# A shifted-window transformer block: attention scores from three products of float16 halves

**Profiler page.** The page is one execution under the profiler, slowest core; times in us unless marked ns, Lnnn a source line. Parts: engine busy times, 40 slices in busy tenths (PEclk is TensorE's granted clock), DMA queues, the critical chain, the costliest instruction groups (busy, mean ns, idle before and its releaser), DMA issues.

```text
span 434.3 us, 10958 instructions; the slowest of 8 cores (419.3 to 434.3 us)
## 1 busy us (share of the span) xinstructions
PE 407.6 (94%) x3952; PEld 273.1 (63%) x3952; DVE 280.9 (65%) x784; ACT 264.2 (61%) x551; POOL 278.3 (64%) x347
## 2 busy tenths in 40 slices
PE   4959789987999999999999999998999999999996
PEld 1828749845846656865675658664677647665543
DVE  3783786698776942898379926974288926763601
ACT  0313442447487887469844896478747597469390
POOL 4928357255748999394894995554836658619581
PEclk9589585798999999999999999999989999999999
DMA  7940100010001110102001300030000110010011
GB/s 189 323 166 10 47 2 3 2 56 2 2 2 58 57 57 2 51 34 86 2 2 58 113 2 2 2 112 3 2 2 2 58 57 2 1 58 2 8 49 57
DMA packets 5508, 18.87 MB, mean 43 GB/s; under 512 B 704, under 2 KB 2112, under 8 KB 5456
## 3 DMA queue, kind: packets, MB, share of 16 engines
q1 hardware_dynamic: 4496, 14.15, 9.8%
q10 hardware_dynamic: 960, 4.02, 3.0%
HBM read 13.35 MB, written 4.82 MB: 42 GB/s over the span
## 4 chain that ended last, share of the span: by engine, by line
PE 75%; DVE 12%; POOL 5%; issue 4%; DMA 2%; ACT 1%; SPq 0%; DVEq 0%; ACTq 0%; POOLq 0%
PE ps L565 25%; PE ps L674 11%; PE ps L783 11%; PE ps L561 7%; PE ps L726 5%; PE ps L573 5%; PE ps L708 4%; PE ps L615 3%; DMA stage_b<-in_w_b 2%; POOL h_lo L1300 2%; DVE stats L1032 2%; DVE bias L1012 2%; DVE xn L1111 1%; DVE xna_lo L1116 1%; PE ps L604 1%
## 5 line engine op out<-in xcount | busy, mean ns | idle before, releaser
L1300 POOL TENSOR_TENSOR h_lo<-gelu,h_hi 128x392 f16<-128x392 f32 x96 | 88.7, 929 | 40.0 <-ACT h_hi L931 38.1
L1307 POOL TENSOR_TENSOR logits<-logits,row_max 128x392 f32<-128x392 f32 x48 | 39.7, 842 | 46.0 <-DVE row_max L1177 45.8
L931 ACT ACTIVATE gelu<-ps,bias 128x392 f32<-128x392 f32 x96 | 60.9, 634 | 8.5 <-PE ps L565 8.5
L931 ACT ACTIVATE h_hi<-ps,bias 128x392 f16<-128x392 f32 x96 | 61.4, 640 | 0.0
L674 PE MATMUL ps<-k_all,q_heads 64*128 64x49 f32 x768 | 55.6, 297 | 4.9 <-issue 2.5
L674 PEld LDWEIGHTS ps<-k_all,q_heads 64*128 64x128 f32 x768 | 52.7, 212 | 9.6 <-issue 8.5
L1316 POOL TENSOR_TENSOR probs<-expd,row_inv 128x392 f32<-128x392 f32 x48 | 39.6, 844 | 24.5 <-DVE row_inv L1190 24.5
L783 PE MATMUL ps<-h_hi,w_hi 128*128 128x392 f16 (+1 forms) x192 | 47.9, 332 | 1.3 <-POOL h_lo L1300 0.8
L783 PE MATMUL ps<-h_hi,w_lo 128*128 128x392 f16 (+1 forms) x192 | 47.5, 329 | 0.0
L783 PE MATMUL ps<-h_lo,w_hi 128*128 128x392 f16 (+1 forms) x192 | 47.5, 329 | 0.0
L1251 POOL TENSOR_TENSOR rstd<-var,power_sb 98x4 f32<-98x4 f32 (+1 forms) x24 | 29.4, 1224 | 28.3 <-DVE less L1043 28.2
(11 more groups left out here) (141 smaller groups left out, 947.6 us busy)
## 6 DMA issues: line engine op xcount, KB each, us to landing
xs<-in_x_win SPq DMA_DIRECT2D x8, 588.0 KB, 4.1
out_dram<-xs SPq DMA_DIRECT2D x7, 588.0 KB, 3.1
xtok<-in_x_tok ACTq DMA_DIRECT2D x6, 588.0 KB
xtok<-in_x_tok SPq DMA_DIRECT2D x2, 588.0 KB
score_bias<-in_mask SPq DMA_DIRECT2D x3, 392.0 KB, 10.9
out_dram<-xs SPq DMA_DIRECT2D x3, 196.0 KB, 1.9
stage<-in_w_fc SPq DMA_DIRECT2D x1, 576.0 KB, 14.7
stage_a<-in_w_a SPq DMA_DIRECT2D x1, 480.0 KB, 11.0
```

Of the source, the lines that this page charges most:

```text
L931: act.activation(tile, bank("f", i, m)[:, 0:T], ACT.Gelu, bias=bias[:, BF1 + j:BF1 + j + 1], scale=1.0 / W_SCALE).then_inc(done, 1)
L1300: pool.tensor_tensor(h_lo[par][:, j, :], gelu[:, i % HT, :], h_hi[par][:, j, :], ALU.subtract).then_inc(low_done, 1)
L1307: pool.tensor_tensor(rows, rows, row_max[:, n, :].unsqueeze(2) .to_broadcast([128, NW, N]), ALU.subtract).then_inc(s_shifted, 1)
```

**Old kernel.**

- span of the slowest core: 434.3 us (all cores 419.3 to 434.3 us)
- TensorE matmul busy: 407.6 us, 94%
- TensorE weight load busy: 273.1 us, 63%
- VectorE busy: 280.9 us, 65%
- ScalarE busy: 264.2 us, 61%
- GpSimd busy: 278.3 us, 64%
- chain that ended last: PE 75%, DVE 12%, POOL 5%, issue 4%, DMA 2%, ACT 1%
- granted TensorE clock in 40 slices, tenths: 9589585798999999999999999999999989999999

**Reference program.**

```python
x = transpose(x, (0, 2, 3, 1)); shortcut = x
xw = windows_7x7(roll(layernorm(x) * g1 + b1, (-3, -3)))        # -1, 49, 192
q, k, v = split_heads(xw @ qkv_w.T + qkv_b)                     # 6 heads of 32
attn = einsum('bnhd,bmhd->bhnm', q * 32 ** -0.5, k)             # the scores, 49 x 49
attn = softmax(attn + rpb + mask)
out = einsum('bhnm,bmhd->bnhd', attn, v) @ proj_w.T + proj_b
x = shortcut + roll(unwindow(out), (3, 3))
h = gelu((layernorm(x) * g2 + b2) @ fc1_w.T + fc1_b)            # 768 wide
x = x + h @ fc2_w.T + fc2_b
```

**Change tried.** The scores become three products of float16 halves (queries high with keys high, high with low, low with high), added up in PSUM. ScalarE writes the high half of each query and key tile, VectorE the low half, and then VectorE makes the masked copies of both query halves, two instructions for each of three tiles. The values stay float32 matmuls. All priorities and the counts of spare PSUM banks in the planner's tables are set anew.

```diff
-TURN_START = (168787, 248487, 153786, 249204, 389275, 369241, 467239, 471120)
+TURN_START = (-21842, -14802, -293, 77570, 248490, 353944, 527368, 673025)
...
-    "queries_act": ("act", 2, 940, -91138), "queries_dve": ("dve", 1, 1080, 302278),
-    "keys_act": ("act", 1, 470, 603506), "keys_dve": ("dve", 2, 540, 58431),
...
+    "queries_keys_hi": ("act", 4, 470, -592490), "queries_keys_lo": ("dve", 4, 540, 259560),
+    "queries_keys_45_hi": ("act", 2, 470, -15575), "queries_keys_45_lo": ("dve", 2, 540, -438629),
+    "spread_queries": ("dve", 3, 900, 354031),
...
     "scores": lambda s, i: [("scores", i - 1, s)] if i % 2 else
-                           [("queries_act", 0, s), ("keys_dve", 0, s)] if i == 0 else
-                           [("queries_act", 1, s), ("queries_dve", 0, s), ("keys_act", 0, s),
-                            ("keys_dve", 1, s)],
+                           [("spread_queries", min(i, 2), s), ("queries_keys_lo", 2 if i == 0 else 3, s)]
+                           + [("queries_keys_45_lo", 1, s)] * (i > 0),
...
-SPARE = {"nt": 2, "qk": 1, "ql": 2, "v": 1, "o": 3, "pj": 2, "yt": 3, "ny": 3, "f": 3}
+SPARE = {"nt": 3, "qk": 3, "ql": 1, "v": 3, "s": 2, "pt": 1, "o": 2, "yt": 2, "ny": 3, "f": 1, "r": 2}
...
-        q_heads = [sb(f"q_heads{i}", [128, NW, 2, NP]) for i in range(3)]
-        k_all = [sb(f"k_all{i}", [128, T]) for i in range(3)]
+        q_full = [sb(f"q_full{i}", [128, 2, T], f16) for i in range(3)]
+        q_heads = [sb(f"q_heads{i}", [128, 2, NW, 2, NP], f16) for i in range(3)]
+        k_hi, k_lo = ([sb(f"{n}{i}", [128, T], f16) for i in range(3)] for n in ("k_hi", "k_lo"))
...
-                queries = q_heads[tile][r, w].rearrange("p a n -> p (a n)")
+                q_part, k = ((0, k_hi), (0, k_lo), (1, k_hi))[product]
+                queries = q_heads[tile][r, q_part, w].rearrange("p a n -> p (a n)")
                 return nc.tensor.matmul(bank("s", n, t)[:, win], queries,
-                                        k_all[tile][r, win], start=True, stop=True,
+                                        k[tile][r, win], start=product == 0, stop=product == 2,
                                         skip_group_check=True)
...
-                    one = window_scores(t, first, w)
-                    two = window_scores(t, second, w)
+                    for product in range(3):
+                        one = window_scores(t, first, w, product)
+                        two = window_scores(t, second, w, product)
...
+            def queries_keys_hi(t, i):
+
+                act.wait_ge(qk_full, 4 * t + i + 1)
...
+                act.activation(k_hi[i % 2][:, :] if i // 2 else q_full[i % 2][:, 0, :],
+                               bank("qk", i, t)[:, 0:T], ID,
+                               bias=bias[:, BQ + i // 2:BQ + i // 2 + 1]).then_inc(qk_hi, 1)
...
+            def queries_keys_lo(t, i):
+                dve.wait_ge(qk_hi, 4 * t + i + 1)
+                halves_of(i % 2, i // 2, bank("qk", i, t), BQ + i // 2).then_inc(qk_lo, 1)
...
+                return dve.scalar_tensor_tensor(lo, src[:, 0:T], bias[:, col:col + 1], hi, ALU.add,
+                                                ALU.subtract)
+
+            def spread_queries(t, tile):
...
                 wait(dve, s_full, 2 * PH * t)
                 for half in range(2):
...
+                    last = dve.tensor_scalar(
+                        q_heads[tile][:, :, :, half, 0:N].rearrange("p a w n -> p (a w) n"),
+                        q_full[tile][:, :, :].rearrange("p a (w n) -> p (a w) n", n=N),
+                        vec[:, HEAD_MASK + half:HEAD_MASK + half + 1], None, ALU.mult)
+                last.then_inc(q_spread, 1)
```

More of the change, by code:

```diff
@@ L60 @@
 LOOKAHEAD = 0.00106
-TURN_START = (168787, 248487, 153786, 249204, 389275, 369241, 467239, 471120)
+TURN_START = (-21842, -14802, -293, 77570, 248490, 353944, 527368, 673025)
 STEPS = {
[L65 to L70, removed]
-    "queries_act": ("act", 2, 940, -91138), "queries_dve": ("dve", 1, 1080, 302278),
-    "keys_act": ("act", 1, 470, 603506), "keys_dve": ("dve", 2, 540, 58431),
[L73 to L84, removed]
[4 rows of a table removed]
-    "hidden": ("pe", HT, 1660, -737623), "activate": ("act", 12, 942, 93481),
-    "hidden_lo": ("pool", 12, 890, -555606), "add_fc2_bias": ("pool", 2, 1200, 164761),
-    "contract": ("pe", 3 * HT, 500, -80496), "contracted": ("dve", 3, 480, 376760),
@@ new lines @@
+    "statistics_1": ("dve", 4, 520, 925749), "deviation_1": ("dve", 1, 900, -1598784),
+    "inverse_1": ("pool", 1, 1300, 452912),
+    "normalise_1": ("pool", 4, 970, -824298),
+    "to_channels_1": ("pe", 3, 340, -225078),
+    "normed_hi_1": ("act", 3, 380, 289813), "normed_lo_1": ("dve", 3, 480, -234696),
+    "queries_keys": ("pe", 2, 1660, -472006), "queries_keys_45": ("pe", 2, 930, 52837),
+    "queries_keys_hi": ("act", 4, 470, -592490), "queries_keys_lo": ("dve", 4, 540, 259560),
+    "queries_keys_45_hi": ("act", 2, 470, -15575), "queries_keys_45_lo": ("dve", 2, 540, -438629),
@@ new lines @@
+    "spread_queries": ("dve", 3, 900, 354031),
+    "values": ("pe", 2, 1640, -278351), "values_act": ("act", 2, 380, -238395),
+    "values_dve": ("dve", 2, 460, 320259),
+    "scores": ("pe", 6, 640, -142849), "biased": ("dve", 6, 480, -66619),
+    "row_maxima": ("dve", 6, 480, -92693), "subtract_max": ("pool", 6, 800, 28689),
+    "exponent": ("act", 6, 420, -119487), "row_sums": ("dve", 6, 480, -227219),
+    "inverse_sums": ("dve", 6, 120, -236174), "normalise": ("pool", 6, 800, -1150732),
@@ new lines @@
+    "turn_probs": ("pe", 8, 290, -465226), "probs_first": ("act", 8, 420, -129123),
+    "probs_second": ("dve", 8, 480, 145641),
+    "attend": ("pe", 8, 500, -381288), "attended_hi": ("act", 2, 940, -123581),
+    "attended_lo": ("dve", 2, 1080, 204788),
+    "project": ("pe", 2, 1700, -504431), "shortcut": ("pool", 2, 1200, -506733),
+    "projected": ("dve", 3, 480, -132478),
[4 rows of a table added]
+    "hidden": ("pe", HT, 1660, -110138), "activate": ("act", 12, 942, 287705),
+    "hidden_lo": ("pool", 12, 890, -511531), "add_fc2_bias": ("pool", 2, 1200, -1183879),
@@ L92 @@
+    "contract": ("pe", 3 * HT, 500, 257062), "contracted": ("dve", 3, 480, -205984),
 }
@@ L102 @@
 SETUP = {("normalise_1", NPAIR - 1, 0): 2200, ("normalise_1", 1, 0): 5900,
-         ("to_channels_1", 2, 0): 1500, ("queries_act", 1, 0): 2200, ("scores", 1, 0): 2600,
+         ("to_channels_1", 2, 0): 1500, ("queries_keys_45_hi", 1, 0): 2200, ("scores", 1, 0): 2600,
          ("biased", 2, 0): 300, ("row_maxima", 1, 0): 2500, ("exponent", 1, 0): 1000,
@@ L123 @@
     "queries_keys_45": lambda s, i: [("normed_lo_1", 2, s), ("scores", 5, s - 1)],
[L124 to L127, removed]
+    "queries_keys_hi": lambda s, i: [("queries_keys", i // 2, s), ("scores", 5, s - 1)],
+    "queries_keys_lo": lambda s, i: [("queries_keys_hi", i, s)],
+    "queries_keys_45_hi": lambda s, i: [("queries_keys_45", i, s), ("scores", 5, s - 1)],
+    "queries_keys_45_lo": lambda s, i: [("queries_keys_45_hi", i, s)],
+    "spread_queries": lambda s, i: [("queries_keys_45_lo", 0, s) if i == 2 else
+                                    ("queries_keys_lo", i, s), ("scores", 5, s - 1)],
     "values": lambda s, i: [("normed_lo_1", 2, s), ("attend", 2 * NPAIR - 1, s - 1)],
@@ L185 @@
 READS = {"normed_lo_1": lambda i: [("nt", i)],
-         "queries_act": lambda i: [(("qk", "ql")[i], 0)], "queries_dve": lambda i: [("qk", 1)],
-         "keys_act": lambda i: [("qk", 3)], "keys_dve": lambda i: [(("qk", 2), ("ql", 1))[i]],
+         "queries_keys_lo": lambda i: [("qk", i)], "queries_keys_45_lo": lambda i: [("ql", i)],
          "values_act": lambda i: [("v", 2 * i)], "values_dve": lambda i: [("v", 2 * i + 1)],
@@ L328, in swin_block @@
         bias = sb("bias", [128, BF1 + HT])
-        q_bias = sb("q_bias", [128, 2, BQ45 + 1])
         rpb_sb = sb("rpb_sb", [128, PH * N])
@@ L381, in swin_block @@
         qkv_hi, fc1_hi, fc2_hi = sem("qkv_hi"), sem("fc1_hi"), sem("fc2_hi")
-        qkv_ready, bias_ready, q_bias_ready = sem("qkv_ready"), sem("bias_ready"), sem("q_bias_ready")
+        qkv_ready, bias_ready = sem("qkv_ready"), sem("bias_ready")
         fc1_ready, fc2_ready = sem("fc1_ready"), sem("fc2_ready")
@@ L401, in swin_block @@
         qk_full = sem("qk_full")
-        ql_full = sem("ql_full")
-        q_by_act, q_by_dve = sem("q_by_act"), sem("q_by_dve")
-        k_by_act, k_by_dve = sem("k_by_act"), sem("k_by_dve")
+        qk_hi, qk_lo = sem("qk_hi"), sem("qk_lo")
+        ql_full, ql_hi, ql_lo = sem("ql_full"), sem("ql_hi"), sem("ql_lo")
+        q_spread = sem("q_spread")
         v_full = sem("v_full")
@@ L441, in emptied @@
             if kind == "qk":
-                return [((q_by_act, 2, 1), (q_by_dve, 1, 1), (k_by_dve, 2, 1), (k_by_act, 1, 1))[i]]
+                return [(qk_hi, 4, i + 1), (qk_lo, 4, i + 1)]
             if kind == "ql":
-                return [((q_by_act, 2, 2), (k_by_dve, 2, 2))[i]]
```

(70 more changed lines are left out.)

**Predicted.** The prediction took TensorE to bound the kernel: 432.2 us less about 10 for faster scores, plus 3 for idle TensorE, gives 425 us, 8 times in 10 between 412 and 440 us.

**Effect.** Faster: a run takes 0.57% less time than it did.

The changed kernel takes 428.7 us (median of 20 runs, 425.98 to 463.66) against 431.75 us (20 runs of the kernel before beside it): the ratio is 0.9943, with a 95% interval of 0.9916 to 0.9969. It is faster, by 0.3 to 0.8%, where 7 us or 1.7% had been forecast. The profiled execution took 429.36 us. In some executions the cores of a die were granted a lower clock and took longer, so the ratios and their intervals leave these out, while the medians in us are of all executions.

The account below looks back on a forecast made before the run.

Parts of the forecast that it names:

- TensorE bounds the kernel, so its time comes through almost whole.: Whole kernel: TensorE is busy 407.6 of 434.3 us, so score time saved there arrives almost whole unless another engine interferes.
- The scores go at the pace of the weight loads, and a float16 product needs half of 53 ns, 27 to 31 ns.: TensorE's scores: loads set the pace; a window falls from 106 to 81 to 93 ns, saving 7 to 13 us.
- VectorE rises to 313 to 334 us.: VectorE: from 280.9 us, losing about 20, gaining 30 for low halves and 22 to 43 for copies; still under TensorE.
- ScalarE stayed level: ScalarE: it trades masked queries for plain high halves, so its busy time stays level.
- Some 2 to 4 us of the saving goes into idle TensorE.: First scores of each window-row pair: about 2 us more waiting for halves and copies, partly idle TensorE, allowed 2 to 4 us.
- The rival, 45 ns for a product and 445 us,: Scores: float16 products stay at 45 ns or more, 135 against 106 ns a window, some 11 us more; slower given 0.25.
- Priorities that move the rest about, with unknown sign,: Rest of the kernel: the new priorities move other steps about, with unknown sign and no size given.

**Why the direction was right and the size was wrong.**

**What sets the outcome.** The saving on TensorE was large, and most of it comes through where nothing is added elsewhere; making the operands' halves took nearly all of it back. With float16 products alone, three per window and masked operands written straight from PSUM as before, the kernel took 413.0 us, 19 us less than the 432.16 us of before beside it. With high halves, low halves and masked copies made as the change makes them, it took 428.7 us. In the order of the kernel before the same work took 450.0 us; leaving out nearly all of VectorE's part of it behind the first pair of window rows brought that down to 428.72 us, so the added work on VectorE costs 21 us in that order. The remaining 16 us to 413.0 us belong to what that run kept: the first pair's full work, the longer chain of high half, low half and copy, and the places of these steps on ScalarE and VectorE. These weren't separated. The order that the new priorities give does the same work in 428.7 in place of 450.0 us. In that order VectorE's part costs less, about 6 us on a core (median 423.7 us with it, 418.1 us without, at like clocks), and the early gaps don't go with it: on core 0 TensorE is idle for 24.8 us between 27 and 160 us with that work and for 26.2 us without. What these gaps and the longer chain each cost wasn't measured.

**TensorE bounds the kernel, so its time comes through almost whole.** Right in the main for the kernel before (19 of 26 us came through with nothing added on other engines), and forecast only "as long as no other engine starts to hold it up". That condition failed. In the changed kernel, computing one product in place of three left the time at 428.34 us.

**The scores go at the pace of the weight loads, and a float16 product needs half of 53 ns, 27 to 31 ns.** This step failed. The removal was put at 7 to 13 us and was 26 us: a float16 product of 49 columns takes 12.6 ns at full clock, 38 ns for a window against 106 ns. The mean duration of one load, 212 ns in float32 and 94 ns in float16, is its latency: several are under way at once (768 loads of 212 ns would be 163 us, and they were busy for 52.7 us), so the ratio of two latencies says nothing of the ratio of two paces. The float16 pace is also quicker than that of a wide product: in the chain of the kernel before, 50 products of 392 columns took 8.42 us, 0.43 ns a column, which would be 21 ns for 49 columns (start us, length us, piece):

```profile
201.17 8.42 PE ps L565 x50
```

The products that alternate use different halves of the partitions (64 rows each), so two of them seem to run side by side; that is not shown, as no run tried them one by one. The Trainium skill, "TensorE: Matmul & The Clock Gate", section "Weight-path perf modes — Fast Weight Load (FWL) and DoubleRow", says that weights of 128 columns are loaded by a faster path for any type but float32. The rows agree as far as they go, 94 against 212 ns for the same 64x128, but they can't say how much of the gain is the load and how much the product itself.

**VectorE rises to 313 to 334 us.** Right. It rose to 322.0 us. The 48 copies took 32.3 us (22 to 43 forecast), the low halves 28.6 us (30 forecast). ScalarE stayed level, 264.2 and 265.8 us.

**Some 2 to 4 us of the saving goes into idle TensorE.** The main miss. A VectorE that stays under TensorE in busy time was taken for room enough. TensorE's idle time rose by 20 us (23 to 43 on core 0), 15 of them between 27 and 160 us, and in that stretch the granted clock fell as well (0.96 to 0.83 from 60 to 100 us). The clock was a term that the sum did not have: on core 0 the work of TensorE outside the scores took some 9 us longer. The engines run their steps in a fixed order, and four of the seven steps from the score products to the probabilities are VectorE's. In the order of before, 41 us more of its work delay those steps (450.0 us); the changed kernel has another order, whose gaps lie at the front. That the added work needs such gaps is argued and not shown. Both terms of the sum were off by much and in opposite directions, so that 428.7 us lay in the range of 412 to 440 us is luck.

**The rival, 45 ns for a product and 445 us,** had the wrong cause: the products were more than three times quicker than that. **Priorities that move the rest about, with unknown sign,** were an open point that mattered much: with the new ones the kernel before took 464.0 us, and with the old ones the new steps took 467.6 us at the least.

**What to carry to other kernels.**

When a change buys TensorE time with work on another engine, price the two apart and run them apart: here the TensorE half alone was worth 19 us and the preparation took back some 16 of them, and in the changed kernel two products fewer were worth nothing. The busy share doesn't tell what added work costs: VectorE was idle for 35% of the span before, and still leaving out its added work was worth 21 us in one order and about 6 us in the other. Priorities belong to the steps that they were set for, and comparing two kernels under one of the two sets says little.

**What the runs showed of the hardware.**

**A copy in SBUF that waits for GpSimd.** The masked copies of 784 float16 elements take 0.41 to 0.44 us (28 of 48 on core 0) or 1.0 to 1.7 us (18 of 48), with two in between. The timeline after, core 0, shows one slow pair of them on VectorE and GpSimd's instructions beside it:

```profile
196.22 0.61 DVE L1135 SCALAR_TENSOR_TENSOR k_lo<-ps,bias,k_hi 128x392 f16<-128x392 f32 x1
196.69 1.49 POOL L1293 TENSOR_TENSOR xs<-xs,vec 128x784 f32<-128x784 f32 x1
196.75 2.67 DVE L1146 TENSOR_SCALAR q_heads<-q_full,vec 128x784 f16<-128x784 f16 x2
198.14 1.05 POOL L1301 TENSOR_TENSOR h_lo<-gelu,h_hi 128x392 f16<-128x392 f32 x1
```

against a pair with GpSimd idle:

```profile
67.50 0.76 DVE L1146 TENSOR_SCALAR q_heads<-q_full,vec 128x784 f16<-128x784 f16 x2
```

The first of the slow pair starts just after GpSimd's addition and ends shortly after it. All 18 slow copies are so: each starts while a GpSimd instruction is under way and ends 0.22 or 0.23 us after that one ends. Seven of the quick copies also start beside a GpSimd instruction, all of them small ones of 98 partitions, so not every one holds a copy up. With 98 elements in place of 784 the copies still took 482 ns on average, 247 ns in the median and 1514 ns at most. The Trainium skill, "SBUF — State Buffer", section "Who interferes with whom", says that a tensor-scalar of VectorE in its two-port mode and a GpSimd instruction exclude each other for the whole instruction: the one that comes second waits. The 18 slow copies agree. So the 732 ns of one copy are 0.42 us of work and 0.3 us of waiting, some 15 us over the 48. In the order of before, with the same work, they took 531 ns on average, so the waiting changes with the order. No run here took the waiting away alone, so its share of the lost gain stays open.

**A third clock.** In the changed kernel with nearly all of VectorE's added work left out, the granted clock stood at 0.81 of 2.4 GHz from 160 to 280 us on core 0. That is neither of the two levels of the other kept traces (0.5 and 1.0). In the executions of that kernel, the cores with a mean granted clock of 0.86 to 0.88 took 435.6 to 440.2 us and those with 0.93 to 0.95 took 412.9 to 421.4 us, so the lower clock cost more than the whole change had gained. The Trainium skill, "TensorE: Matmul & The Clock Gate", section "Seeing it yourself", tells of a peak-current limit that takes a whole die to 13/16 of the clock, 0.8125, once three of its cores run dense matmuls. The number agrees; that it was this limit is not shown. TensorE was busy for 119.9 of those 120 us, but this alone doesn't bring the level: in the kernel before it was busy for 118.8 to 119.5 of the same 120 us on all eight cores, at a granted clock of 0.99 or 1.00.
